# A two-layer cross-attention and expert model: the end of the routing stage written out step by step

### What is the reference?

```python
x = x + _L0_xattn_ref(_layernorm(x), ctx, ctx, ...)   # mLSTM heads, 8 of 32, gated decay matrix
x = x + _L0_ffn_ref(_layernorm(x), ...)               # 8 experts, top 2, capacity C
x = x + _L1_xattn_ref(_layernorm(x), ctx, Wq, bq, Wv, bv)
x = x + _L1_ffn_ref(_layernorm(x), ...)               # 3 blocks of two quantised + low-rank linears

# _L0_ffn_ref, S = tokens, E = 8, C = int(1.25 * S / E)
logits = xf @ gate_w + gate_b
topk_p, topk_i = top_k(softmax(logits), 2)
rank = jnp.cumsum(mask.astype(jnp.int32), axis=0)     # place of a token among those of its expert
slot = jnp.where(mask & (rank <= C), rank - 1, C)     # over capacity: dropped
h = relu(einsum('ecd,edh->ech', x_pad[idx], w1) + b1)
out = (einsum('ech,ehd->ecd', h, w2) + b2) * tok_w
final = zeros.at[idx].add(out)

# _L1_xattn_ref
v = value @ Wv + bv
context = softmax((query @ Wq + bq) @ v.T) @ v
```

### What does the change do?

The pipeline's extra turns are removed from the loops of all four engines, and their work is written out in a new order. On GpSimd the last three inverse roots (one of heads, two of rows) go ahead of the scatters of the last six sequences. On VectorE the last two pairs of sequences go through the choice of experts one right after the other, then both through the ranks. TensorE takes the logits of the last sequences ahead of the second weight and the second value group; the ranks of the last pairs get a part of another PSUM bank; and the third value group moves from behind the last expert to the end of this stage, in another PSUM bank, so the first transposes of slots wait for its copy.

```diff
-        VT_BANK = (4, 4, 2, 0)
+        VT_BANK = (4, 4, 4, 0)
...
+        def rank_bank(j):
+            return bank[7][:, 64:64 + 2 * E] if j < RANKS_APART else bank[3][:, 0:2 * E]
...
-            for i in range(LAST):
-                if 2 <= i < NB + 2:
+            for i in range(NB + 1):
+                if i >= 2:
                     head_rms(i - 2)
-                if 3 <= i < NB + 3:
+                if i >= 3:
                     norm2(i - 3)
-                if 7 <= i < NB + 7:
+                if 7 <= i:
                     scatter(i - 7)
+            head_rms(NB - 1)
+            norm2(NB - 2)
+            norm2(NB - 1)
+            for b in range(NB - 6, NB):
+                scatter(b)
...
-                               bank[2 + pair % 2][0:R, :]).then_inc(lb_copied, 1)
+                               bank[2][0:R, :]).then_inc(lb_copied, 1)
...
-            for i in range(LAST):
+            for i in range(NB):
...
-                if i == NB - 1:
-                    lora(0)
-                if i == NB:
-                    ffn_weight(0)
-                if i == NB + 1:
-                    ffn_weight(1)
-                    lora(1)
-                if i == NB + 2:
-                    copy_vT(0)
-                if i == NB + 3:
-                    ffn_weight(2)
-                    lora(2)
-                if i == NB + 4:
-                    w1_first(0)
-                    copy_vT(1)
-            ffn_weight(3)
+            heads_from_psum(NB - 2)
+            lora(0)
+            heads_from_psum(NB - 1)
+            copy_xn2T(NB - 4)
+            ffn_weight(0)
+            copy_xn2T(NB - 3)
+            lora(1)
+            copy_vT(0)
+            copy_xn2T(NB - 2)
+            copy_xn2T(NB - 1)
+            w1_first(0)
+            ffn_weight(1)
+            copy_vT(1)
+            lora(2)
+            for l in range(2, NL):
+                ffn_weight(l)
+            copy_vT(2)
             act.wait_ge(topdiff_ready, 1)
             nc.scalar.activation(wtop[:, :, 0], wtop[:, :, 1], ACT.Exp).then_inc(topexp_ready, 1)
-            ffn_weight(4)
-            ffn_weight(5)
...
-            copy_vT(2)
...
-                ranks = bank[7][:, 64:64 + 2 * E].rearrange("p (b e) -> p b e", b=2)
+                at = rank_bank(j)
+                ranks = at.rearrange("p (b e) -> p b e", b=2)
...
-            for i in range(LAST):
+            for i in range(NB):
...
-                if NB + 1 <= i <= NB + 2:
-                    weight_lo(i - NB - 1)
-                if i == NB + 4:
-                    weight_lo(2)
+            def heads(b):
+                sum_squares(b)
+                den_1(b)
+                den_2(b)
+                den_3(b)
+                mean_square(b)
+            def residual(b):
+                scale_heads(b)
+                add_heads(b)
+                stats2(b)
+                aggr2(b)
+                var2(b)
+            def route(j):
+                add_router_bias(j)
+                largest(j)
+                largest_at(j)
+                chosen_no(j)
+                chosen_mask(j)
+                both_masks(j)
+                seen_1(j)
+                seen_2(j)
+            def to_slots(j):
+                rank_1(j)
+                rank_2(j)
+                slot_1(j)
+                slot_2(j)
+            weigh(2 * NB - 1)
+            heads(NB - 2)
+            norm2(NB - 4)
+            residual(NB - 3)
+            heads(NB - 1)
+            norm2(NB - 3)
+            residual(NB - 2)
+            route(NB // 2 - 3)
+            residual(NB - 1)
+            norm2(NB - 2)
+            to_slots(NB // 2 - 3)
+            norm2(NB - 1)
+            weight_lo(0)
+            route(NB // 2 - 2)
+            route(NB // 2 - 1)
+            to_slots(NB // 2 - 2)
+            to_slots(NB // 2 - 1)
+            w1_second(0, 0)
+            weight_lo(1)
+            w1_second(0, 1)
+            for l in range(2, NL):
+                weight_lo(l)
             vec.tensor_tensor(wtop[:, :, 1], top_v[:, :, 1], top_v[:, :, 0], ALU.subtract).then_inc(topdiff_ready, 1)
-            weight_lo(3)
-            w1_second(0, 0)
-            weight_lo(4)
-            w1_second(0, 1)
-            weight_lo(5)
...
-                if b >= 3 and b % 2 == 1:
+                if 3 <= b < NB - 4 and b % 2 == 1:
...
             def ranks(j):
                 pe.wait_ge(mask_ready, j + 1)
-                dst = bank[7][:, 64:64 + 2 * E]
+                if j >= RANKS_APART:
+                    pe.wait_ge(c_ready, 2 * NB)
+                    pe.wait_ge(rank_read, j)
...
-                    pe.wait_ge(c_ready, 2 * NB - 1 + pair)
+                if pair == 0:
+                    pe.wait_ge(c_ready, 2 * NB - 1)
                 else:
-                    pe.wait_ge(lb_copied, pair - 1)
+                    pe.wait_ge(lb_copied, pair)
...
-                        ins = turn(bank[2 + pair % 2][0:R, at:at + P], lb_sb[:, 2 * pair + k, c, :])
+                        ins = turn(bank[2][0:R, at:at + P], lb_sb[:, 2 * pair + k, c, :])
...
-                elif g == 1:
-                    pe.wait_ge(vT_copied, DC)
-                elif g == 2:
+                elif g < NG - 1:
+                    pe.wait_ge(vT_copied, DC * g)
+                else:
                     pe.wait_ge(relu_ready, E * FC)
...
-            for i in range(LAST):
+            for i in range(NB):
                 if 1 <= i <= NB:
                     values(2 * i - 2)
-                if i == NB:
-                    weight(0)
...
-                if i == NB - 1:
-                    turn_lora(0)
-                if i == NB:
-                    weight(1)
-                    turn_lora(1)
-                if i == NB + 1:
-                    attn_values(0)
-                if i == NB + 2:
-                    weight(2)
-                if i == NB + 3:
-                    turn_lora(2)
-                if i == NB + 4:
-                    attn_values(1)
-            weight(3)
-            weight(4)
-            weight(5)
+            values(2 * NB - 2)
+            turn_lora(0)
+            logits(NB - 5)
+            values(2 * NB - 1)
+            turn_xn2(NB - 4)
+            weight(0)
+            turn_lora(1)
+            logits(NB - 4)
+            turn_xn2(NB - 3)
+            attn_values(0)
+            ranks(NB // 2 - 3)
+            logits(NB - 3)
+            turn_xn2(NB - 2)
+            turn_xn2(NB - 1)
+            logits(NB - 2)
+            logits(NB - 1)
+            weight(1)
+            turn_lora(2)
+            ranks(NB // 2 - 2)
+            attn_values(1)
+            ranks(NB // 2 - 1)
+            for l in range(2, NL):
+                weight(l)
+            attn_values(2)
...
                     if first:
-                        pe.wait_ge(vT_copied, 2 * DC)
+                        pe.wait_ge(vT_copied, (NG - 1) * DC)
...
-            attn_values(2)
...
```

More of the change, by code:

```diff
@@ L212, in mega_kernel @@
         FIRST_BANK = (6, 7, 0, 1)
-        VT_BANK = (4, 4, 2, 0)
+        VT_BANK = (4, 4, 4, 0)
+        RANKS_APART = NB // 2 - 3
+        def rank_bank(j):
+            return bank[7][:, 64:64 + 2 * E] if j < RANKS_APART else bank[3][:, 0:2 * E]
         TO_SCORE, TO_ATTEND, TO_NORM = 3, 4, 5
@@ L1656, in ranks @@
                 pe.wait_ge(mask_ready, j + 1)
-                dst = bank[7][:, 64:64 + 2 * E]
+                if j >= RANKS_APART:
+                    pe.wait_ge(c_ready, 2 * NB)
+                    pe.wait_ge(rank_read, j)
+                dst = rank_bank(j)
                 mm(dst, tri_bf[:, :], mask_bf[:, j % 2, :, :].rearrange("p b e -> p (b e)"), start=True, stop=False)
@@ L1666, in turn_lora @@
                     pe.wait_ge(ffnw_in, 48)
-                if pair < 2:
-                    pe.wait_ge(c_ready, 2 * NB - 1 + pair)
+                if pair == 0:
+                    pe.wait_ge(c_ready, 2 * NB - 1)
                 else:
-                    pe.wait_ge(lb_copied, pair - 1)
+                    pe.wait_ge(lb_copied, pair)
                 for k in range(2):
```

### Where does the old version spend its time?

How to read it: one execution, slowest core, us unless ns; L and a number is a source line. 1 busy time by engine, 2 the same in 40 slices (tenths; PEclk the granted TensorE clock), 3 DMA queues, 4 the chain that set the end, 5 groups by cost and what they waited for, 6 DMA issues and landing times.

```text
span 473.9 us, 8960 instructions
## 1 busy us (share of the span) xinstructions
PE 420.8 (89%) x2681; PEld 352.7 (74%) x2681; DVE 362.9 (77%) x1155; ACT 276.2 (58%) x682; POOL 224.1 (47%) x211
## 2 busy tenths in 40 slices
PE   1867999999999599999999999958888889989994
PEld 0634777777765399999999999546766778869773
DVE  5728989999764475796697678068998789989985
ACT  1748988888424273564556445125666378587670
POOL 5303234878766334034124304288885376656620
PEclk9986999999977789999999999979999899999999
DMA  9996000111000424545636420121100000000014
GB/s 258 245 364 237 1 1 2 58 55 40 28 20 25 147 90 146 168 155 164 215 93 224 148 90 30 50 89 55 39 20 2 1 0 3 1 0 0 0 36 143
DMA packets 34431, 40.79 MB, mean 86 GB/s; under 512 B 7630, under 2 KB 30182, under 8 KB 34264
## 3 DMA queue, kind: packets, MB, share of 16 engines
q1 hardware_dynamic: 29064, 32.41, 21.4%
q0 software_dynamic: 3728, 7.86, 5.1%
q10 hardware_dynamic: 1600, 0.05, 0.2%
HBM read 31.93 MB, written 11.53 MB: 92 GB/s over the span
## 4 chain that ended last, share of the span: by engine, by line
PE 63%; issue 9%; DVE 9%; POOL 9%; ACT 5%; DMA 3%; DVEq 0%; SPq 0%; POOLq 0%; ACTq 0%
PE bank L1525 7%; PE bank L1611 6%; POOL gath L510 6%; PE bank L1626 6%; PE bank L1791 5%; PE bank L1792 5%; PE bank L1793 5%; PE bank L1774 4%; PE bank L1775 4%; PE bank L1776 4%; PE bank L1599 3%; PE bank L1688 2%; POOL rstd L527 2%; PE bank L1926 2%; PE bank L1596 2%
## 5 line engine op out<-in xcount | busy, mean ns | idle before, releaser
L495 POOL TENSOR_TENSOR w_lo<-w_raw,w_hi 128x1024 fp32r<-128x1024 f32 x16 | 38.9, 2448 | 93.8 <-ACT w_hi L752 93.8
L1791 PE MATMUL bank<-w_hi,h_hi 128*128 128x256 f32 (+1 forms) x192 | 55.2, 287 | 0.1
L1792 PE MATMUL bank<-w_lo,h_hi 128*128 128x256 f32 (+1 forms) x192 | 53.8, 280 | 0.0
L1793 PE MATMUL bank<-w_hi,h_lo 128*128 128x256 f32 (+1 forms) x192 | 53.8, 280 | 0.0
L1271 DVE CAST h_hi<-h_ring 128x320 fp32r<-128x320 f32 x48 | 44.3, 934 | 11.3 <-ACT h_ring L760 11.3
L760 ACT ACTIVATE h_ring<-bank,b_cur 128x320 f32<-128x320 f32 x64 | 32.2, 527 | 22.4 <-DVE h_lo L1265 15.4
L510 POOL DMA_INDIRECT gath<-experts_dram,dest x32 | 33.9, 1060 | 22.3 <-DMA experts_dram<-y_sb 14.4
L1626 PEld LDWEIGHTS bank<-v_aug,scratch 128*128 128x128 f32 x256 | 33.4, 191 | 14.4 <-issue 10.9
L521 POOL TENSOR_TENSOR hg_lo<-xnT,hg_hi 128x512 fp32r<-128x512 f32 x24 | 31.0, 1296 | 23.5 <-ACT hg_hi L791 23.5
L1774 PE MATMUL bank<-xT_hi,w_hi 128*128 128x320 f32 x128 | 40.7, 318 | 1.1 <-issue 1.1
L464 POOL TENSOR_TENSOR small<-small,mhalf 128x8 f32<-128x8 f32 x16 | 26.6, 1665 | 31.0 <-DVE small L1056 31.0
(11 more groups left out here) (221 smaller groups left out, 1306.5 us busy)
## 6 DMA issues: line engine op xcount, KB each, us to landing
w_raw<-in_L_ffn_w SPq DMA_DIRECT2D x16, 1024.0 KB, 5.5
slots_dram<-zero_row POOLq DMA_DIRECT2D x1, 2560.0 KB, 15.0
xres<-in_x SPq DMA_DIRECT2D x4, 512.0 KB, 7.7
ctx_tok<-in_ctx SPq DMA_DIRECT2D x4, 512.0 KB, 8.5
xin<-slots_dram SPq DMA_DIRECT2D x8, 256.0 KB, 4.9
experts_dram<-y_sb SPq DMA_DIRECT2D x8, 256.0 KB, 3.1
wraw<-in_L_ffn_qweights SPq DMA_DIRECT2D x6, 256.0 KB, 10.5
out_x<-o_sb SPq DMA_DIRECT2D x3, 512.0 KB, 2.9
```

What stands on the lines that cost most here:

```text
L495: pool.tensor_tensor(w2_lo[:, half, :], w2_raw[:, half, :], w2_hi[:, half, :].bitcast(F32), ALU.subtract).then_inc(w2_lo_ready, 1)
L1791: mm(dst, h_hi[:, f, ms], w2_hi[:, f, :], start=(f == 0), stop=False)
L1792: mm(dst, h_hi[:, f, ms], w2_lo[:, f, :], start=False, stop=False)
L1793: ins = mm(dst, h_lo[:, f, ms], w2_hi[:, f, :], start=False, stop=(f == FC - 1))
```

### How fast was the old version?

| what | before |
|---|---|
| time, median of 3 runs | 475.92 us |
| profiled execution's own time | 475.74 us |
| its span in the trace | 473.9 us |
| mean granted TensorE clock | 0.952 |
| TensorE matmul busy | 420.8 us (89%) |
| VectorE busy | 362.9 us (77%) |
| ScalarE busy | 276.2 us (58%) |
| GpSimd busy | 224.1 us (47%) |

### What did the forecast say?

The prediction took a chain from the last pair's masks through ranks, scatters and slots to the first expert as the bound. From 475.9 it took 0.5 (earlier transposes) and 3.3 (slow clock saved): 472.0 us, range 467.5 to 476.5.

### Did it help?

Slower: a run takes 3.1% more time than it did.

The changed kernel takes 487.87 us (median of four runs, 485.35 to 488.99) against 474.07 us for the kernel before: the ratio is 1.0311 with a 95% interval of 1.0245 to 1.0378, so it is slower by 3%. The granted clock is given as a share of full speed; 0.50 is the lower of its two levels.

What follows compares the result with a forecast made beforehand.

Steps and rivals of the forecast that it cites:

- The scatters would start near 138.5 us and end near 154, so that the slots come 2 to 3 us earlier: GpSimd's twelve scatters behind the last root, about 15.2 us, would end near 154 instead of 157; slots 2 to 3 us earlier.
- Weights and third group end near 160 to 161, the group at the 4.02 us of a warm TensorE: On TensorE before the first transposes, which would start only about 0.5 us earlier than 161.28.
- A TensorE that hardly idles gains about 3 us of clock in the first expert: First expert's 24 matmuls, 6.71 us busy at clock 0.51, would take about 3.3 us; 3.3 us taken off the sum.
- The transposes would also wait for the third group's copy: The first slots' transposes now also wait for the third value group and its copy, ending near 160 to 161.
- The place behind the last expert counts for nothing: The place the third group leaves behind the last expert lies beside transfers and gathers; nothing counted for it.
- The strongest way to the other side: Third group at low clock, 5.84 us, after weights ending near 157.5; transposes freed near 164.5: 479 us, no chance of its own.

### Why was the prediction wrong?

The prediction was 472.0 us, a little faster; the kernel takes 487.87 us, 3% slower.

The main cause is TensorE's own queue, which ends the stage and runs longer at half clock. The change moved the second weight out of the place where it filled a wait, ahead of the logits, and put it between the last logits and the last ranks. That left TensorE idle 2.40 us there, put 4.60 us of weight at half clock ahead of the last two pairs' ranks, and left TensorE at a granted clock of 0.50 for three stretches, 129.1 to 139.2, 142.7 to 152.9 and 159.7 to 173.4 us (before, 128.1 to 134.9, 141.7 to 148.5, and again from 158.9 us, while it waited for the slots). From the last sequence's causal matmul to the first expert's second layer TensorE is busy 61.21 us in the changed kernel; the same number of matmuls, 244, takes 53.21 us in the old order with the third group moved, and 52.59 us in the changed kernel with the second weight alone put back. That last kernel takes 476.92 us against 475.26 us before, a ratio of 1.0067 (1.0015 to 1.0120). Its trace is 11.0 us shorter in this stretch than that of the changed kernel: 8.6 us of busy time and 2.4 us of idle.

The busy time isn't the weight's own, which runs at half clock in either place, and not the first stretch at half clock, which is about as long with the weight put back (128.1 to 138.3 us) and begins in the changed kernel ahead of the idle. With the weight put back the other two stretches are missing up to the first transposes: the second value group takes 3.68 us instead of 5.51, and the four weights behind the last ranks with the third group 14.0 us instead of 20.4; the first expert gives back 1.5 us, and the first group and small matmuls make up the rest. That this order brought most of the loss is shown; why the later falls of the clock come with it is not. The wait of 0.96 us ahead of the last logits, behind which the second fall comes, is there with the weight put back too (0.95 us), without a fall.

Step by step:

- *The scatters would start near 138.5 us and end near 154, so that the slots come 2 to 3 us earlier.* Wrong in sign. They start at 141.97 us and the last is issued at 161.03. GpSimd waits 5.07 us, since the ranks of the third last pair (the place of each token among those of its expert, from which the scatters get their destinations) now stand behind the first value group (6.1 us), and 4.28 us more, since those of the next pair stand behind the second weight. The prediction followed GpSimd's own order and not what TensorE had queued ahead of each rank.
- *Weights and third group end near 160 to 161, the group at the 4.02 us of a warm TensorE.* This is the step that failed most. The transposes start at 176.47 us. No sum of TensorE's queue was made, and its own price pointed past the time it gave: before, the last weight ended at 157.5 us, and 4.02 us more is 161.5 without the copy. Four weights now stand behind the last ranks where three stood, the last two of them run at 4.6 us each instead of 2.5, and the group takes 5.34 us. Nor was 4.02 us a warm group: at full clock throughout it takes 3.60 us, as in the old order with the third group moved.
- *A TensorE that hardly idles gains about 3 us of clock in the first expert.* The size was about right where it was looked for, though 3.3 us was the price of 24 matmuls at full clock and 3.4 the saving: from the transposes to the second layer 10.47 us instead of 13.32. What was not looked for is the clock ahead of it, 0.70 up to the transposes where it was 0.81.
- *The transposes would also wait for the third group's copy.* They do (1.45 us behind it). The group alone is not dear: moved in the kernel before, with nothing else changed, it gives 474.35 us against 476.48.
- *The place behind the last expert counts for nothing.* Right: 299.3 us from the first expert's second layer to the end before, 299.6 after.
- *The strongest way to the other side* named the right shape, a third group that ends late at the low clock, but with weights that end no earlier than before, near 157.5 us. They ended at 169.7, 12.2 us later; less the 2.85 us that the first expert gained, that is about the distance from the 479 us it gave.

How the loss divides between the idle and the place of the weight is not one number. Filling the idle with useless matmuls, with the weight left ahead of the ranks, gave 480.27 us against 474.19; moving the weight behind the ranks, with the idle left open, gave 478.36. By the medians that leaves 6.1 and 4.2 of the 13.8 us, by the ratios 1.4% in both, each by another course of the clock, so they don't add. Moving the ranks up alone (484.16 us) or taking the third group back alone (483.31 us), against 476.48 us, leaves 7.7 and 6.8, and another order on VectorE alone, without the 0.34 us wait (481.20 against 475.26 us), 5.9. These sizes are rough: beside the ranks and the third group the kernel before took 468.35 to 477.49 us, and the median with the ranks up lies only 3.7 us under that of the changed kernel, with ranges that overlap. Each of these steps takes back a part, and only the weight put back in its gap takes back most (1.7 us are left by the medians, about 3 by the ratio).

The page "TensorE: Matmul & The Clock Gate" of the Trainium skill says in Part 1 that a monitor sets the gate "based on how busy the PE has been recently". The run with the added matmuls agrees as far as the group right behind them goes, 3.60 us instead of 6.28; the run with the weight put back, where TensorE works through the same idle, still ran most of that group at half clock (5.24 us).

What stays open is why the clock falls among the weights behind the last ranks: in the changed kernel it does so behind a wait of 0.34 us. Such a wait of 0.33 or 0.34 us stands among these weights in four of the ten traces; in three the fall comes behind it (the changed kernel, the third group put back, the gap filled), in the fourth, with the weight put back, it doesn't, and in the six without the wait these weights keep full clock. So the wait is a suspect; no run here takes it away with the clock unchanged up to it.

### What carries over to other kernels?

When a tail is written out in a new order, add up the queue of the engine that has the filler work up to the point that everything waits for, and price its matmuls at both clocks; a chain that gets shorter on other engines is worth little behind it: with the ranks moved up the last scatter was issued 6 us earlier, and the transposes still waited for TensorE until 168.07 us. Filler that sits in a wait hides its own time and keeps TensorE busy; before it is moved, look in the new order for the wait that it leaves open and for what it now stands in front of.

### What did the runs show of the hardware?

- Useless work made a kernel faster: 1.95 us of matmuls in a 2.40 us idle ahead of the logits, and the median went from 13.8 us above the kernel before (487.87 against 474.07) to 6.1 us above it (480.27 against 474.19).
- The clock can fall to half inside a stretch without a long idle: in the changed kernel TensorE was 6.28 of 6.60 us busy from 151.0 to 157.6 us and all but 0.02 of the next 2.8 us, and from 160.4 to 169.5 us it had a clock of 0.50 while busy throughout. The weights behind the last ranks ran at full clock in the traces of six of the eight experiments, and the mean clock differed between executions of one kernel (0.938 to 0.948 for the changed one).
